# Transformer block on one core: a feed-forward part in two phases, with the down product by Strassen's seven half-size products per batch

### What does this kernel compute?

```python
mod = (silu(c) @ wmod).reshape(8, 6, 1, -1)
sa, ca, ga, sb, cb, gb = (mod[:, i] for i in range(6))   # ga, gb kept away from 0
h = layernorm(x) * (1 + ca) + sa
x = x + ga * attention(h, wq, wk, wv, wo)                # 4 heads of 128, causal, rotary
h = layernorm(x) * (1 + cb) + sb
x = x + gb * (relu(h @ W1 + b1) @ W2 + b2)               # W1 512x2048, W2 2048x512
```

### What does the change do?

The feed-forward part has two phases. In the first, all up products of all batches are made. For each of 8 block pairs of a batch, four blocks of activations (two halves of the inner width by two halves of the tokens) go to a staging tile; VectorE and GpSimd make four sums and differences of them, and all seven tiles go to DRAM (`a_operands`). In the second phase the down product of each batch is made by seven products of half-size matrices (Strassen's scheme in Winograd's form): the operand tiles are read back from DRAM, split into high and low parts by ScalarE and VectorE, multiplied with seven combinations of W2's quarters, and each product is added to the parts of the output that it belongs to, for one product through the tile `u_sum`. The residual is loaded once more for that. The layer norm is done in place in `x1_group`, two chunks for each batch, those of batch 0 beside the end of attention; W1 is brought in pieces in another order (`W1_ORDER`), two of them ahead of the first blocks.

```diff
+HALF_I = IB // 2
+STEPS = 4 * HALF_I
+PAIR_AT, SUM_AT, MEAN_AT, CENTER_AT, SQUARE_AT, VAR_AT, ROW_AT, DEV_AT = 1, 2, 5, 6, 7, 12, 13, 15
+NORM_AT = [18, 19, 20, 21]
+SECOND = 9
+W1_ORDER, W1_STAGE = [0, 4, 1, 5, 2, 6, 3, 7], [0, 0, 1, 0, 1, 0, 1, 0]
+W1_AT = [None, None, 3, 5, 9, 13, 17, 20]
+PRODUCTS = [0, 1, 5, 4, 6, 2, 3]
+SUMS = [[("u", (0, 0))], [("z", (0, 0))], [("z", "u")], [("z", (1, 1)), ("z", (0, 1)), ("u", (0, 1))],
+        [("z", "u"), ("u", (1, 1)), ("u", (1, 0))], [("z", (0, 1))], [("z", (1, 0))]]
+ADDED = [2 * sum(len(ops) for ops in SUMS[:j + 1]) for j in range(7)]
+SUM_LIST = [op for ops in SUMS for op in ops]
+RINGS, LAG_EVAC = 6, 5
 
...
@@ -94,12 +106,21 @@
     return 8 * (b - 1) + where.index((h, k)), 0 if k == 0 else 1
 
 
+def last_touch(j, o):
+
+    at = sum(len(ops) for ops in SUMS[:j]) + o
+    source, target = SUM_LIST[at]
+    found = [e for e in range(at) if target in SUM_LIST[e] or (source == "u" and SUM_LIST[e][1] == "u")]
+    return max(found, default=None)
...
+    a_d = nc.dram_tensor("a_operands", [B, 7, P, HALF_I, CW], F32, kind="Internal").ap()
...
+            def load_w1(n):
+                m, j = W1_ORDER[n], W1_STAGE[n]
+                if n == 1:
+                    sp.wait_ge(w1_lo_made, 1)
+                if n == 2:
+                    for slot in range(RES):
+                        sp.wait_ge(x1_out[slot], 16 * stored_before(8 * B, slot, RES))
+                if n > 2:
+                    sp.wait_ge(w1_lo_made, n - 1)
+                sp.dma_start(w1_stage[j][:], t["W1"][2 * m:2 * m + 2].rearrange("i p k c -> p i k c")).then_inc(w1_in[j], 16)
...
+            def store_blocks(n):
+                b, i = divmod(n, HALF_I)
+                sp.wait_ge(relu_done, 4 * (n + 1))
+                sp.dma_start(a_d[b, 0:3, :, i, :].rearrange("q p t -> p q t"), a_stage[:, n % 2, 0:3, :]).then_inc(a_out[n % 2], 16)
+
+            def store_differences(n):
+                b, i = divmod(n, HALF_I)
+                sp.wait_ge(t13_done, 2 * (n + 1))
+                sp.wait_ge(t4_done, n + 1)
+                sp.dma_start(a_d[b, 3:7, :, i, :].rearrange("q p t -> p q t"), a_stage[:, n % 2, 3:7, :]).then_inc(a_out[n % 2], 16)
+
+            def load_w2(j):
+                dh, kh = divmod(j, 2)
+                if j == 0:
+                    sp.wait_ge(h2T_lo_done, KB * CHUNKS)
+                sp.dma_start(w2_f32[j][:], t["W2"][kh * HALF_I * P:(kh + 1) * HALF_I * P, dh * 2 * P:(dh + 1) * 2 * P].rearrange(
+                    "(k p) d -> p k d", p=P)).then_inc(w2_in[j], 16)
+
+            def load_operands(r):
+                step = 2 * r
+                bj, kb = divmod(step, HALF_I)
+                b, j = divmod(bj, 7)
+                if r == 0:
+                    sp.wait_ge(a_out[0], 32 * HALF_I * B // 2)
+                if r == 4 * 7:
+                    sp.wait_ge(a_out[1], 32 * HALF_I * B // 2)
+                if r >= 4:
+                    sp.wait_ge(op_lo_done, 2 * (r - 4) + 2)
+                sp.dma_start(operand[:, r % 4], a_d[b, PRODUCTS[j], :, kb:kb + 2, :]).then_inc(op_in[r % 4], 16)
+
+            def load_xo(b):
+                if b == 0:
+                    sp.wait_ge(a_out[1], 32 * HALF_I * B // 2)
+                if b == 1:
+                    sp.wait_ge(combo_lo_made, 7)
+                if b >= 2:
+                    sp.wait_ge(out_done[b % 2], 64 * (b // 2))
+                sp.dma_start(xo[b % 2][:], x1T[b].rearrange("(m p) t -> p m t", p=P)).then_inc(xo_in[b % 2], 16)
+
+            def store_out(b, j):
+                dh, c = {1: (0, 0), 4: (1, 1), 5: (0, 1), 6: (1, 0)}[j]
+                sp.wait_ge(added, added_by(7 * b + j))
+                sp.dma_start(outT[b, dh * 2 * P:(dh + 1) * 2 * P, c * CW:(c + 1) * CW].rearrange("(m p) t -> p m t", p=P),
+                             xo[b % 2][:, 2 * dh:2 * dh + 2, c * CW:(c + 1) * CW]).then_inc(out_done[b % 2], 16)
...
+            for b in range(B):
+                for i in range(HALF_I):
+                    n = b * HALF_I + i
+                    more = b + 1 < B
+                    if i == 0 and more:
+                        if b == 0:
+                            load_group(2)
+                        load_group(2 * b + 3)
+                    if i == 6 and b + 2 < B:
+                        load_group(2 * b + 4)
+                    if i == 0 and not more:
+                        for j in range(4):
+                            load_w2(j)
+                    if b == 0 and i < 5:
+                        load_w1(3 + i)
+                    if i == 3 and more:
+                        variance_to_columns(2 * b + 2)
+                        deviation_to_rows(2 * b + 2)
+                    if i == 5 and more:
+                        variance_to_columns(2 * b + 3)
+                        deviation_to_rows(2 * b + 3)
+                    if n == HALF_I * B - 1:
+                        for r in range(4):
+                            load_operands(r)
+                    store_blocks(n)
+                    store_differences(n)
+
+            for r in range(4, 7 * B * 4 + 8):
+                if r < 7 * B * 4:
+                    load_operands(r)
+                if r == 8:
+                    load_xo(0)
+                done = (r - 11) // 4
+                if r % 4 == 3 and done >= 0:
+                    b, j = divmod(done, 7)
+                    if j in (1, 4, 5, 6):
+                        store_out(b, j)
+                    if j == (4 if b == 0 else 2) and b + 1 < B:
+                        load_xo(b + 1)
             for j in range(2):
-                sp.wait_ge(out_done[j], 16 * CHUNKS // 2)
+                sp.wait_ge(out_done[j], 64 * B // 2)
 
...
-            def up(f, i):
-                n = f * IB + i
-                if i == 0:
-                    pe.wait_ge(h2T_lo_done, KB * (f + 1))
-                if n >= 2:
-                    pe.wait_ge(relu_done, n - 1)
-                if f == 0 and i % 2 == 0:
-                    pe.wait_ge(w1_lo_made, i // 2 + 1)
+                pe.matmul(stat_ps(f), mean_of[:], tmp(f)["hi"][:], start=True, stop=False)
+                pe.matmul(stat_ps(f), mean_of[:], tmp(f)["lo"][:], start=False, stop=True).then_inc(done, 1)
+
+            def up(b, i, q):
+                n = (b * HALF_I + i) * 4 + q
+                dh, c = q % 2, q // 2
+                block = i + HALF_I * dh
+                if i == 0 and dh == 0:
+                    pe.wait_ge(h2T_lo_done, KB * (2 * b + c + 1))
+                if n >= 4:
+                    pe.wait_ge(relu_done, n - 3)
+                if b == 0 and c == 0 and i % 2 == 0:
+                    pe.wait_ge(w1_lo_made, W1_ORDER.index(block // 2) + 1)
                 for kb in range(KB):
...
-            def down(f, i):
-                n = f * IB + i
-                pe.wait_ge(a_lo_done, n + 1)
-                if f == 0 and i % 2 == 0:
-                    pe.wait_ge(w2_lo_made, i // 2 + 1)
-                for m in range(KB):
-                    if i == 0 and f > 0:
-                        pe.wait_ge(summed, KB * (f - 1) + m + 1)
+            def down(b, j, kb):
+                n = 7 * b + j
+                step = n * HALF_I + kb
+                p = PRODUCTS[j]
+                if kb == 0:
+                    if n >= 4:
+                        pe.wait_ge(added, added_by(n - 4))
+                        if (n - 4) % 7 == 0:
+                            pe.wait_ge(u_made, 2 * ((n - 4) // 7 + 1))
+                    if b == 0:
+                        pe.wait_ge(combo_lo_made, j + 1)
+                    if n == 0:
+                        pe.wait_ge(relu_done, 4 * HALF_I * B)
+                pe.wait_ge(op_lo_done, step + 1)
+                for m in range(2):
                     cols = slice(m * P, (m + 1) * P)
-                    ins = three(pe, z_ps[m], w2_hi[:, i, cols], w2_lo[:, i, cols], aT_hi[:, i % 2, :], aT_lo[:, i % 2, :],
-                                i == 0, i == IB - 1)
-                    if i == IB - 1:
-                        ins.then_inc(z_done, 1)
+                    ins = three(pe, z_ps(n, m), combo_hi[p][:, kb, cols], combo_lo[p][:, kb, cols],
+                                op_hi[step % RINGS][:], op_lo[step % RINGS][:], kb == 0, kb == HALF_I - 1)
+                ins.then_inc(op_used, 1)
 
             def outputs_before(slot):
...
+            for b in range(B):
+                for step in range(STEPS):
+                    up(b, step // 4, step % 4)
+                    for c in range(2):
+                        if b + 1 < B and step == SECOND * c + MEAN_AT:
+                            statistics(2 * b + 2 + c, sum_lo, mean_done)
+                        if b + 1 < B and step == SECOND * c + VAR_AT:
+                            statistics(2 * b + 2 + c, square_lo, var_done)
+
+            for b in range(B):
+                for j in range(7):
+                    for kb in range(HALF_I):
+                        down(b, j, kb)
...
```

(208 more changed lines are left out.)

437 lines of the change are left out of this document (197 added, 240 removed), and 5 rows, old and new, of the table PLACE.

### What did one profiled run look like?

One profiled execution on the slowest core, in us unless ns is written; L12 is line 12 of the kernel. 1 busy time (PEld: TensorE's weight loads), 2 busy tenths in 40 slices (PEclk: granted clock), 3 DMA queues, 4 the chain that ended last, 5 costly groups with the idle time before them and its releaser, 6 DMA issues.

```text
span 2828.1 us, 33974 instructions
## 1 busy us (share of the span) xinstructions
PE 2731.5 (97%) x13064; PEld 2247.3 (79%) x13064; DVE 1283.8 (45%) x2108; ACT 1109.9 (39%) x2029; POOL 1038.7 (37%) x691
## 2 busy tenths in 40 slices
PE   3999999999999999999799999999999999999999
PEld 1787888877888888888588888888888888888887
DVE  4454445457767666676543233333333332332321
ACT  2232333346656666665343233232333222333222
POOL 2343434468777777776430111101111011111110
PEclk7999999999999999999899999999999999999999
DMA  5887889642333333333220110101100011010100
GB/s 173 216 197 161 169 165 196 156 144 87 108 105 112 109 115 105 102 108 128 94 82 31 34 34 4 34 30 34 34 4 34 30 34 34 4 35 30 34 19 15
DMA packets 162850, 236.38 MB, mean 84 GB/s; under 512 B 39792, under 2 KB 72816, under 8 KB 162688
## 3 DMA queue, kind: packets, MB, share of 16 engines
q1 hardware_dynamic: 162688, 234.20, 31.2%
HBM read 150.14 MB, written 84.02 MB: 83 GB/s over the span
## 4 chain that ended last, share of the span: by engine, by line
PE 90%; DVE 4%; DMA 2%; POOL 1%; SPq 1%; issue 1%; ACT 1%; ACTq 0%; DVEq 0%
PE banks L283 29%; PE banks L285 28%; PE banks L284 28%; PE banks L668 4%; DVE neg_max L1120 1%; DMA ln_stats<-mean_rstd 1%; POOL probs L1352 1%; DVE pT_lo L1137 1%; PE banks L651 1%; PE banks L587 0%; DMA qk_rows<-qk_stage 0%; DVE oT_lo L1147 0%; SPq L328 0%; DMA x1T<-x_res 0%; SPq L472 0%
## 5 line engine op out<-in xcount | busy, mean ns | idle before, releaser
L1224 DVE TENSOR_TENSOR aT_lo<-relu,aT_hi 128x512 fp32r<-128x512 f32 x256 | 189.6, 740 | 900.0 <-ACT aT_hi L960 899.9
L959 ACT ACTIVATE relu<-banks,b_columns 128x512 f32<-128x512 f32 x256 | 176.6, 690 | 782.1 <-PE banks L285 782.1
L1352 POOL TENSOR_SCALAR probs<-probs,inv_sum 128x512 f32<-128x512 f32 (+6 forms) x256 | 425.8, 1675 | 103.3 <-DVE inv_sum L1127 102.7
L283 PE MATMUL banks<-h2T_hi,w_hi 128*128 128x512 f32 x1024 | 399.3, 390 | 12.1 <-DVE h2T_lo L1218 12.1
L285 PE MATMUL banks<-h2T_hi,w_lo 128*128 128x512 f32 x1024 | 399.4, 390 | 0.0
L284 PE MATMUL banks<-h2T_lo,w_hi 128*128 128x512 f32 x1024 | 399.3, 390 | 0.0
L285 PE MATMUL banks<-aT_hi,w_lo 128*128 128x512 f32 x1024 | 398.5, 389 | 0.0
L283 PE MATMUL banks<-aT_hi,w_hi 128*128 128x512 f32 x1024 | 398.3, 389 | 0.0
L284 PE MATMUL banks<-aT_lo,w_hi 128*128 128x512 f32 x1024 | 398.3, 389 | 0.0
L882 ACT ACTIVATE pT_hi<-banks 128x512 fp32r<-128x512 f32 (+3 forms) x384 | 188.1, 490 | 232.6 <-PE banks L668 232.2
L1137 DVE TENSOR_TENSOR pT_lo<-banks,pT_hi 128x512 fp32r<-128x512 f32 (+3 forms) x384 | 212.4, 553 | 110.0 <-ACT pT_hi L882 109.5
(11 more groups left out here) (132 smaller groups left out, 5162.1 us busy)
## 6 DMA issues: line engine op xcount, KB each, us to landing
qk_rows<-qk_stage SPq DMA_DIRECT2D x128, 256.0 KB, 4.4
xn<-in_x SPq DMA_DIRECT2D x16, 1024.0 KB, 6.4
xt<-in_xT SPq DMA_DIRECT2D x16, 1024.0 KB, 8.4
v_rows<-v_stage SPq DMA_DIRECT2D x64, 256.0 KB, 4.3
x_res<-in_xT SPq DMA_DIRECT2D x64, 256.0 KB, 3.3
x1T<-x_res SPq DMA_DIRECT2D x64, 256.0 KB, 2.0
x_group<-x1T SPq DMA_DIRECT2D x16, 1024.0 KB, 5.0
out<-x_group SPq DMA_DIRECT2D x16, 1024.0 KB, 4.2
```

The lines of the kernel that those rows point to most:

```text
L283: pe.matmul(out, a_hi, b_hi, start=start, stop=False)
L959: act.activation(relu[:, i % 2, :], a_ps[i % 2], ACT.Relu, bias=b1_cols[:, i:i + 1])
L1224: dve.tensor_tensor(aT_lo[:, i % 2, :], relu[:, i % 2, :], aT_hi[:, i % 2, :].bitcast(F32), ALU.subtract).then_inc(a_lo_done, 1)
L1352: pool.tensor_scalar(p, p, inv_sum[:, g % 2, i:i + 1], None, ALU.mult).then_inc(norm_done, 1)
```

### How long did it take before?

| | |
|---|---|
| time, median of 3 | 2826.88 us (2826.66 to 2827.22) |
| the profiled execution's own time | 2829.89 us |
| its span | 2828.1 us |
| TensorE matmul busy | 2731.5 us, 97% |
| TensorE weight load busy (beside the matmuls) | 2247.3 us, 79% |
| VectorE / ScalarE / GpSimd busy | 45% / 39% / 37% |
| mean granted TensorE clock | 0.991 of full |
| HBM read / written | 150.14 / 84.02 MB |

### Did it help?

The edit saved 2.3% of the run time.

| | before | after |
|---|---|---|
| time, median | 2827.05 us (4 runs, 2826.66 to 2828.57) | 2763.77 us (4 runs, 2760.45 to 2766.32) |
| ratio | | 0.9773, 95% interval 0.9761 to 0.9785 |
| span of the profiled execution | 2828.1 us | 2762.1 us |

The changed kernel is 63 us faster by the medians, 66.0 us by the two profiled executions. From the page of the kernel after: TensorE's and VectorE's busy time (share of the span, instructions), the DMA load in 40 slices, the bytes.

What follows compares the result with a forecast made beforehand. TensorE was taken as the limit where the change acts. From 2826.9 us, -87.3 for saved matmuls, +2.5 hand-over, +5 first-addition wait, +1.5 start and +5 bursts gave 2754 us, range 2740 to 2785.

Steps and rivals of the forecast that it cites:

- bursts: Down phase: bursts of residual loads may cost another 5 us in all.
- The saved matmuls: Down products on TensorE: 2688 matmuls instead of 3072, 384 fewer on the path at 0.2274 us each, -87.3 us.
- The feed: Down phase: DMA must bring operands and move residual and output at 249 GB/s; a window before moved 311 GB/s.
- The start: Start of feed-forward: normalising chunk 1 and second W1 piece precede the second block, chunk 0 begins earlier; 0 to +3 us.
- The hand-over between the phases: Between up and down phases: last relu, first operand's split and its low part follow each other, adding 2.5 us.
- The first products of batch 0: VectorE's first addition waits for the biased residual behind 16 GpSimd sums (20.6 us); TensorE then waits some 5 us.
- The strongest way to the other side: Down phase: operand loads behind residual hold only 200 GB/s, 144 us over eight batches, about 2893 us; slower overall given 0.05.

### Why was the prediction nearly right, and 10 us short?

The forecast was 2754 us, range 2740 to 2785; measured were 2763.8 us, a ratio of 0.9773 (0.9761 to 0.9785). The main cause of the gain is the 384 matmuls that seven half-size products save against eight: with the seventh product's matmuls issued twice, so that the count was that of before, the kernel took 2848.4 us, 84.6 more than the change, and its down phase 86.5 us more. By the profiled executions the difference was -66.0 us where the sum had -73.3; the miss is small in part by luck, as 13.1 us too little at the start of the down phase stood against 5 us set down for bursts that did not come.

- **The saved matmuls (forecast -87.3 us): right.** TensorE was the limit before with no gap that counts, so its step of 0.227 us times the count is the price, and the doubled product measured 0.225 us for each.
- **The feed (forecast: holds, 249 GB/s needed): right.** From 2180 to 2750 us TensorE lost 0.2 us, with DMA at a share of 0.72 and 244 GB/s, and seven residual loads among the operands. The 5 us set down for bursts were not found in any later batch. VectorE, forecast at 1.04 us of work in a step of 1.36, was busy 407 of these 570 us, 0.97 a step.
- **The start (forecast 0 to +3 us): right as a net sum.** In the profiled executions attention ended 5.5 us later, the 12.2 us gap was gone, and 8.2 us of new excess stood in the up phase (the largest parts a wait of 4.1 us for the low part of W1's second piece, and behind it 13 matmuls at the lower clock level, 2.6 us): +1.5 us. The forecast had the wait for the piece, but neither the clock nor a later end of attention, so its size is partly luck. Shortly before attention's end TensorE waits for VectorE's residual, 1.9 to 2.5 us in all six traces of kernels with the two phases and not in the trace before; that the layer norms now made beside it cause this was not tested, and attention's end also moves by itself between runs.
- **The hand-over between the phases (forecast 2.5 us, for the last relu and the first operand's two parts): 3.3 us.**
- **The first products of batch 0 (forecast: one wait of 5 us): the step that failed, in size.** The down phase lost 18.1 us, nearly all in its first 40. The forecast had VectorE's first addition wait for the biased residual, which GpSimd makes only behind 16 sums of weights. That wait was there and ended in a TensorE gap of 7.2 us, but three things were left out. First, the sums cannot be priced by GpSimd alone: beside VectorE each took 1.69 us, not 1.29, and VectorE's split of an operand 1.66 us instead of 0.69, more than the 1.36 us in which TensorE uses it. With 12 of the 16 sums moved into the phase before, the down phase was 5.9 us shorter; with 12 sums that nobody reads put back in their place it was as long as before. Second, the residual load, which the sum let arrive in time: in the change it landed 0.6 us before the sums ended, and with the 12 sums moved a gap of 7.8 us stayed, as the 2 MB load went out 11.2 us into the phase and took 11.4 us to land. Third, after the gap of 7.2 us 12 matmuls went at the lower clock level, 0.2 us more each, 2.4 us.
- **The strongest way to the other side (feed at 200 GB/s, 2893 us) did not come.** In the fullest 10 us of the stretch where everything was asked for at once DMA moved 365 to 383 GB/s.

The sums made early and VectorE's first addition made one product later, together, took 13.2 us of the 18.1 away (down phase 614.5 us for 627.7; ratio 0.9727, 0.9714 to 0.9740). Alone they took 5.9 and 5.3 us. The rest is a 1.8 us gap behind the residual load and small steps that no run took apart.

The Trainium skill, on the page "SBUF — State Buffer", section "Who interferes with whom", says that a VectorE instruction with two SBUF inputs contends with a GpSimd instruction that reads SBUF. The trace agrees: a split, two inputs in SBUF, took 0.69 us alone and 1.66 beside sums of 1.69 us. The same section calls the contention "an exclusive lock". One split and one sum went by in each 1.69 us, less than the 0.69 + 1.29 = 1.98 us of both alone, so here neither waited for the other's whole length, and the measurement decides. The page "DMA: Bandwidth & Descriptors", section "Specifications", gives some 358 GB/s as the HBM limit of one core, a stack's 716 divided by its two cores. This kernel runs on one core only, and the fullest windows of these runs show 365 to 383 GB/s over 10 us, a little above that share.

### What carries over to other kernels?

Where TensorE is full, count its instructions: fewer matmuls pay at their step time, even for twice the HBM traffic, as long as the windows show DMA and the splitting engine below their limits. A phase change is another matter than either phase: one-time work of GpSimd there (weights, bias) slows VectorE's own, and an in-order VectorE that waits for it stops the feed; make such work in the phase before, and put the first use of a late load as far back as its PSUM bank allows. When a fix brings half of what it should, look at what now ends the same gap: here the sums were replaced by the load behind them, the gap stayed at 7.8 us, and only both fixes together gave 13 us.

### What did the runs show of the hardware?

- VectorE's 128x512 split with two SBUF inputs took 0.69 us alone and 1.66 beside GpSimd's sums, and GpSimd's operation 1.69 instead of 1.29: both lose, VectorE more than twice over.
- A DMA share of 0.98 to 1.00 stood beside 365 to 383 GB/s, in packets of 2.5 to 3.9 KB on average, while a 2 MB load issued among the operand loads took 10.2 to 12.0 us to land in the six profiled executions.
- TensorE gaps of 7.2 and 7.8 us were followed by the lower clock level (matmuls at 0.43 us for 0.23), for 5 us where it was counted; gaps of 1.7 and 1.8 us were not. Behind the gap of 3.3 us between the phases the clock stayed up in four profiled executions and fell in two. Beside the end of attention and the first up products gaps of 2.3 and 2.5 us were followed by it in one execution (8 and 7 matmuls), gaps of 1.9 to 2.5 us at the first of these places in the five others were not: the length of a gap alone did not decide it.
- The matmuls at the lower level cost nothing where another engine set the pace: behind the 3.3 us gap the 43rd matmul came 11.8 us after the first with them and without.
